# Order of copies in attention, and of transposes, gathers and scatters in the experts of a transformer layer

### What does this kernel compute?

```python
h = _layernorm(x) * (1 + ca) + sa
scores = einsum('bqgrd,bkgd->bgrqk', q, k) * scale + bias      # bias = -slope * sqrt(i - j), causal
attn = softmax(scores)
x = x + ga * (einsum('bgrqk,bkgd->bqgrd', attn, v) @ Wo.T)
h = _layernorm(x) * (1 + cb) + sb
top_scores, top_idx = top_k(h @ gate_w.T + gate_b + bias, 2)
comb = sum(one_hot(top_idx, E) * softmax(top_scores)[..., None])
hid = silu(einsum('td,ehd->teh', h, w1) + b1)
y = einsum('teh,edh->ted', hid, w2) + b2
x = x + gb * einsum('ted,te->td', y, comb)
```

### Which lines change?

In attention, ScalarE copies the transposed reciprocals at step 13 ahead of that step's block copy and exponentials, not behind them. In the experts the loop body is eight tiles in place of four; TensorE transposes the inputs two tiles ahead of the tile it turns, not one, and does so behind the turn of the hidden values; ScalarE copies in the same order. GpSimd gathers tile k + 4 in front of the scatter of tile k, not behind it; index and weight buffers are eight, the input buffers stay four. The index copy of the scatter no longer stands behind the wait for the scatter before. The wait for the last output moves from GpSimd to SP.

```diff
@@ attention, ScalarE
                     for b in range(BLOCKS):
+                        if b == 13:
+                            reciprocals(n)
                         if DRAINER[b] == "A":
                             copy(n, b)
                         if n or b:
                             after(pieces_of(n * BLOCKS + b - 1))
-                        if b == 13:
-                            reciprocals(n)
@@ experts
-    RX, RY = 4, 2
+    RX, RY, RW = 4, 2, 8
+    BODY = 8
+    LAST = ST // BODY - 1
...
+                sp.wait_ge(y_out, ST * 16)
@@ experts, TensorE
+        def ahead(n, l, by):
+            return (n, l + by) if l + by < BODY else (n + 1, l + by - BODY)
...
-                    for l in range(RX):
-                        ahead = l < RX - 1 or more
-                        after = (n, l + 1) if l < RX - 1 else (n + 1, 0)
-                        if ahead:
-                            transposes(*after)
+                    for l in range(BODY):
                         turn(n, l)
-                        if ahead:
-                            up(*after)
+                        if l < BODY - 2 or more:
+                            transposes(*ahead(n, l, 2))
+                        if l < BODY - 1 or more:
+                            up(*ahead(n, l, 1))
                         down(n, l)
@@ experts, ScalarE
-                        if ahead:
-                            input_copy(*after)
                         hidden_copy(n, l)
-                        if ahead:
-                            tanh(*after)
+                        if l < BODY - 2 or more:
+                            input_copy(*ahead(n, l, 2))
+                        if l < BODY - 1 or more:
+                            tanh(*ahead(n, l, 1))
@@ experts, VectorE
-                dve.sem_inc(y_done, RX)
@@ experts, GpSimd
                 def gather(n, l):
                     pool.wait_ge(tx_done, k + 1)
-                    pool.wait_ge(y_done, k + 1)
...
-                def add(n, l):
-                    if l or not isinstance(n, int) or n:
-                        pool.wait_ge(y_out, k * 16)
-                    nc.gpsimd.tensor_copy(goal[:, l:l + 1], slot_row[:, bass.ds(k, 1)]).then_inc(goal_done, 1)
-                    pool.wait_ge(y_done, RX + k + 1)
-                    pool.wait_ge(goal_done, k + 1)
+                def add(n, l, first):
+                    nc.gpsimd.tensor_copy(goal[:, l % RX:l % RX + 1], slot_row[:, bass.ds(k, 1)]).then_inc(goal_done, 1)
+                    pool.wait_ge(goal_done, k + 1)
+                    pool.wait_ge(y_done, k + 1)
+                    if l or not first:
+                        pool.wait_ge(y_out, k * 16)
...
-                        add(n, l)
-                        gather(n + 1, l)
+                        if l < BODY - RX or more:
+                            gather(*ahead(n, l, RX))
+                        add(n, l, first)
...
-                pool.wait_ge(y_out, ST * 16)
```

More of the change, by code:

```diff
@@ L1304, in run_experts @@
         hzt = m.sb("e_hzt", [P, 2, PADH])
-        where = m.sb("e_where", [P, RX], U32)
+        where = m.sb("e_where", [P, RW], U32)
         goal = m.sb("e_goal", [P, RX], U32)
-        weight = m.sb("e_weight", [P, RX, B * E])
+        weight = m.sb("e_weight", [P, RW, B * E])
         yb = m.sb("e_yb", [P, DM])
@@ L1330, in run_experts @@
         goal_done = m.sem("e_goal_done")
-        weight_in = [m.sem(f"weight_in{k}") for k in range(RX)]
+        weight_in = [m.sem(f"weight_in{k}") for k in range(RW)]
         bias_done = m.sem("e_bias_done")
@@ L1352, in transposes @@
                 def transposes(n, l):
-                    k = n * RX + l
-                    pe.wait_ge(x_in[l], (n + 1) * 16)
+                    k = n * BODY + l
+                    pe.wait_ge(x_in[l % RX], (n * (BODY // RX) + l // RX + 1) * 16)
                     pe.wait_ge(xtt_done, k + 1)
                     for c in range(C):
-                        last = nc.tensor.transpose(tx[l % 2][:, c, :], xt[:, l, c * P:(c + 1) * P], idn[:])
+                        last = nc.tensor.transpose(tx[l % 2][:, c, :], xt[:, l % RX, c * P:(c + 1) * P], idn[:])
                     last.then_inc(tx_done, 1)
                 def up(n, l):
-                    k = n * RX + l
+                    k = n * BODY + l
                     e = nc.tensor.value_load(tile_expert[0:1, bass.ds(k, 1)], min_val=0, max_val=E - 1)
@@ L1388, in body @@
                 def body(n, more):
-                    for l in range(RX):
-                        ahead = l < RX - 1 or more
-                        after = (n, l + 1) if l < RX - 1 else (n + 1, 0)
-                        if ahead:
-                            transposes(*after)
+                    for l in range(BODY):
                         turn(n, l)
-                        if ahead:
-                            up(*after)
+                        if l < BODY - 2 or more:
+                            transposes(*ahead(n, l, 2))
+                        if l < BODY - 1 or more:
+                            up(*ahead(n, l, 1))
                         down(n, l)
                 transposes(0, 0)
+                transposes(0, 1)
                 up(0, 0)
-                with pe.Fori(0, ST // RX - 1) as n:
+                with pe.Fori(0, LAST) as n:
                     body(n, True)
-                body(ST // RX - 1, False)
+                body(LAST, False)
             @block.scalar
@@ L1429, in body @@
                 def body(n, more):
-                    for l in range(RX):
-                        ahead = l < RX - 1 or more
-                        after = (n, l + 1) if l < RX - 1 else (n + 1, 0)
-                        if ahead:
-                            input_copy(*after)
+                    for l in range(BODY):
                         hidden_copy(n, l)
-                        if ahead:
-                            tanh(*after)
+                        if l < BODY - 2 or more:
+                            input_copy(*ahead(n, l, 2))
+                        if l < BODY - 1 or more:
+                            tanh(*ahead(n, l, 1))
                 input_copy(0, 0)
+                input_copy(0, 1)
                 tanh(0, 0)
-                with act.Fori(0, ST // RX - 1) as n:
+                with act.Fori(0, LAST) as n:
                     body(n, True)
-                body(ST // RX - 1, False)
+                body(LAST, False)
             @block.vector
@@ L1468, in hidden, with output @@
                                                    in1=z[:, l % 2, :], op0=ALU.add, op1=ALU.mult).then_inc(hz_done, 1)
-                def output(n, l):
-                    k = n * RX + l
+                def output(n, l, first):
+                    k = n * BODY + l
                     e = nc.vector.value_load(tile_expert[0:1, bass.ds(k, 1)], min_val=0, max_val=E - 1)
@@ L1483, in output @@
                                                        op1=ALU.mult).then_inc(part_done, 1)
-                    if RY <= l or not isinstance(n, int) or n:
+                    if l >= RY or not first:
                         dve.wait_ge(y_out, (k - RY + 1) * 16)
@@ L1488, in output, with body @@
                     nc.vector.tensor_tensor(ys[:, l % RY, :], part[:, 0, :], part[:, 1, :], ALU.add).then_inc(y_done, 1)
[L1490 to L1496, removed]
+                def body(n, more, first):
+                    for l in range(BODY):
+                        if l < BODY - 1 or more:
+                            hidden(*ahead(n, l, 1))
+                        output(n, l, first)
                 hidden(0, 0)
[L1499 to L1502, removed]
+                body(0, True, True)
+                with dve.Fori(1, LAST) as n:
+                    body(n, True, False)
+                body(LAST, False, False)
             @block.gpsimd
@@ L1513, in gather @@
                     apart(pool, m.passed)
-                    pool.indirect_dma_start(xt[:, l, :], None, h2_dram,
+                    pool.indirect_dma_start(xt[:, l % RX, :], None, h2_dram,
                                             bass.IndirectOffsetOnAxis(ap=where[:, l:l + 1], axis=0),
-                                            bounds_check=NT * P - 1, oob_is_err=False).then_inc(x_in[l], 16)
+                                            bounds_check=NT * P - 1, oob_is_err=False).then_inc(x_in[l % RX], 16)
                     pool.indirect_dma_start(weight[:, l, :], None, weight_dram,
@@ L1519, in gather, with body @@
                                             bounds_check=NT * P - 1, oob_is_err=False).then_inc(weight_in[l], 16)
-                def add(n, l):
-                    k = n * RX + l
-                    if l or not isinstance(n, int) or n:
+                def add(n, l, first):
+                    k = n * BODY + l
+                    nc.gpsimd.tensor_copy(goal[:, l % RX:l % RX + 1], slot_row[:, bass.ds(k, 1)]).then_inc(goal_done, 1)
```

(22 more changed lines are left out.)

### What does the profiler show before the change?

One profiled execution on the slowest core, in us unless ns is written; L12 is line 12 of the kernel. 1 busy time (PEld: TensorE's weight loads), 2 busy tenths in 40 slices (PEclk: granted clock), 3 DMA queues, 4 the chain that ended last, 5 costly groups with the idle time before them and its releaser, 6 DMA issues. The chain is left out here.

```text
span 2270.9 us, 50220 instructions
## 1 busy us (share of the span) xinstructions
PE 1934.4 (85%) x17520; PEld 1370.8 (60%) x17521; DVE 1519.5 (67%) x3313; ACT 1222.6 (54%) x2287; POOL 416.3 (18%) x556
## 2 busy tenths in 40 slices
PE   3999689899898898998989989959973799999985
PEld 1555377777777777777777777735552455554442
DVE  4554377777777777777777777747667455655553
ACT  0222388888888888888888888801114222222221
POOL 0000000000000000000000000000000566666664
PEclk7999699999999999999999999979975899999998
DMA  7543421111021211111211111046655344444443
GB/s 251 163 159 110 108 64 27 46 46 46 27 65 26 59 33 44 46 45 27 64 27 53 39 45 28 9 148 211 210 176 171 63 82 83 84 76 80 80 76 56
DMA packets 121523, 184.52 MB, mean 81 GB/s; under 512 B 20620, under 2 KB 72972, under 8 KB 118552
## 3 DMA queue, kind: packets, MB, share of 16 engines
q1 hardware_dynamic: 78072, 97.48, 15.3%
q0 software_dynamic: 22528, 46.75, 10.5%
q10 hardware_dynamic: 20736, 37.76, 4.7%
HBM read 116.63 MB, written 65.30 MB: 80 GB/s over the span
## 5 line engine op out<-in xcount | busy, mean ns | idle before, releaser
L746 PE MATMUL a_t<-a_idn,a_xs 128*128 128x128 f32 x4352 | 632.8, 277 | 76.5 <-ACT a_rt L691 72.0
L620 DVE CUSTOM_DVE_ANT_0 a_xs<-a_s,a_dist 128x1024 f32<-128x1024 f32 (+7 forms) x512 | 503.6, 988 | 253.0 <-PE a_s L721 250.0
L669 ACT ACTIVATE a_xs<-a_xs,a_mn 128x1664 f32<-128x1664 f32 (+15 forms) x512 | 613.4, 1199 | 97.2 <-DVE a_mn L620 95.1
L746 PEld LDWEIGHTS a_t<-a_idn,a_xs 128*128 128x128 f32 x4352 | 497.2, 141 | 191.5 <-ACT a_rt L691 76.3
L721 PE MATMUL a_s<-a_kp,a_qp 128*128 128x512 f32 (+3 forms) x1280 | 448.8, 416 | 51.2 <-DVE a_mn L620 32.7
L685 ACT ACTIVATE a_pt<-a_t 128x512 f32<-128x512 f32 x704 | 396.8, 587 | 134.8 <-PE a_t L746 134.1
L630 DVE COPY a_pt<-a_t 128x512 f32<-128x512 f32 x384 | 264.0, 688 | 43.1 <-PE a_t L746 42.9
L758 PE MATMUL a_o<-a_pt,v_all 128*32 128x128 f32 x8704 | 290.7, 275 | 0.0
L586 POOL COPY a_recw<-a_rec 128x256 f32<-128x256 f32 x64 | 25.7, 401 | 1376.0 <-DVE a_rec L636 1376.0
L721 PEld LDWEIGHTS a_s<-a_kp,a_qp 128*128 128x128 f32 x1280 | 205.4, 193 | 78.6 <-DVE a_mn L620 59.5
L758 PEld LDWEIGHTS a_o<-a_pt,v_all 128*32 128x32 f32 x8704 | 221.9, 109 | 49.0 <-issue 40.6
(11 more groups left out here) (145 smaller groups left out, 1786.5 us busy)
## 6 DMA issues: line engine op xcount, KB each, us to landing
a_qp<-q_dram SPq DMA_DIRECT2D x256, 128.0 KB, 3.2
p_xt<-x SPq DMA_DIRECT2D x32, 256.0 KB, 3.2
q_dram<-p_hi ACTq DMA_DIRECT2D x32, 256.0 KB, 2.5
q_dram<-p_lo ACTq DMA_DIRECT2D x32, 256.0 KB, 2.8
a_kp<-k_dram SPq DMA_DIRECT2D x32, 256.0 KB, 5.7
o_dram<-a_os POOLq DMA_DIRECT2D x128, 64.0 KB, 1.8
g_ot<-o_dram SPq DMA_DIRECT2D x32, 256.0 KB, 4.1
g_xt<-x SPq DMA_DIRECT2D x32, 256.0 KB, 2.7
```

The costliest lines, as they stand in the source:

```text
L620: nc.vector.tensor_tensor_reduce(out=xs[:, n % XR, r, row:row + b - a], in0=sp_ps[hs % 2][:, 0:b - a], in1=dst[:, off + a:off + b], scale= ...
L669: nc.scalar.activation(xs[:, n % XR, r, a:b], xs[:, n % XR, r, a:b], ACT.Exp, scale=-1.0, bias=mn[:, n % XR, r, 1 + small:2 + small], accu ...
L746: last = nc.tensor.transpose(bank(n, b)[:, r * P:(r + 1) * P], xs[:, n % XR, r, b * P:(b + 1) * P], idn[:])
```

### How fast was the old version?

| | us |
|---|---|
| three runs | 2261.59, 2275.57, 2273.05 |
| median | 2273.05 |
| the profiled execution's own time | 2272.73 |
| its span | 2270.9 |

### Did it help?

Faster: a run takes 2.8% less time than it did.

| | before | after |
|---|---|---|
| median us | 2270.07 (4 runs) | 2207.34 (4 runs, 2202.01 to 2209.74) |
| the profiled execution: time, span | 2272.73, 2270.9 | 2202.01, 2200.2 |

The kernel is faster: 0.9724 of the time before, 95% interval 0.9696 to 0.9752, or 62.7 us by the medians. The profiled execution is the fastest of its four, so the spans differ by 70.7 us.

A forecast was written before the change was run, and what follows sets the result against it. The prediction took TensorE, waiting for ScalarE's reciprocals' copy, to bound attention and a full GpSimd to bound the experts. It summed 2273 - 53 - 5 = 2215 us, between 2188 and 2245.

The forecast's parts named there:

- more than 1 us: Attention, step 13: issued first, ScalarE's copy of the transposed reciprocals comes more than 1 us earlier, removing nearly the whole wait.
- three quarters of the 70.9 us of wait: Attention: the share of TensorE's wait for the reciprocals' copy counted as gain, 53 us.
- this discount: Attention: the 0.37 us delay of step 13's copy and exponentials returns in part as waits, so only 53 us counted.
- about 1.2 us: Attention, step 13: length given to the exponential standing in front of the reciprocals' copy.
- The strongest way to slower: Attention: ScalarE's exponentials pace TensorE, 0.37 us added in 64 pairs, 24 us, giving 2297 us; slower by over 1%: 0.03.
- 5 us for the experts: Experts: GpSimd is full and keeps about 6.5 to 6.8 us per tile, so 5 us gained, not 34.
- a gather round that moves into the start: Experts' start: one gather round moves to where GpSimd waits for the first output; part of the 5 us.
- the last wait's move to SP: Experts' end: the last wait moves to SP; part of the 5 us.
- The upside of 20 us: Experts: about 20 us more if GpSimd's copies are held up less at the new phase.

### Why was the prediction right, and where its sizes were off?

**The main cause.** ScalarE's copy of the transposed reciprocals frees the PSUM bank that TensorE needs two steps later. It stood behind a block copy (0.59 us) and an exponential (0.39 to 1.15 us in 63 of the 64 pairs of query blocks, none in one); put first, it ends in time in most pairs. Its end came 3.5 us after the transposition that it reads before the change and 2.2 us after (medians), 1.3 us earlier, as the prediction's "more than 1 us" had it. The change in attention alone made the kernel 65.3 us faster (2274.44 to 2209.17 us), and TensorE's wait for that copy fell from 72.0 to 10.0 us. With the copy half way back, behind the block copy alone, the wait rose by 16.4 us and the kernel by 16 us. Wait and time move nearly one for one: TensorE paces attention, and is busy for 270 of 300 us there before and 285 of 300 after.

**Attention: the mechanism was right, the term too small.** The prediction took three quarters of the 70.9 us of wait, 53 us, on the ground that the 0.37 us by which the block copy and the exponentials come later would return in part as waits. With the change in attention alone the gain was 65 us, and 10.0 us of the wait stayed. The step that failed is this discount: TensorE's wait for VectorE's minima stayed at 29.0 us, and its wait for block copies of ScalarE at 2.4 us. ScalarE had the room: before, it waited for TensorE's transpositions for 130.4 us in attention, after for 77.4 us. That the delay was taken out of this idle time is read from these rows. Less weighty, the prediction put the exponential in front of the copy at about 1.2 us, which is the mean of all of attention's exponentials; those that stood there were shorter, as said above.

**The strongest way to slower, attention paced by ScalarE, was wrong.** It gave 2297 us. Had ScalarE set the pace, less waiting of TensorE would have changed nothing; instead the kernel's time followed the place of the copy in both runs that moved it alone, 65 us faster at the front and 16 us less so behind the block copy.

**Experts: little came of the 34 us, as predicted, and GpSimd is the reason.** The prediction counted 5 us for the experts in place of TensorE's 34 us of wait. With the experts' change alone the kernel took 2270.78 against 2274.44 us, although TensorE's 34.0 us of wait for the inputs' copy was gone. The prediction read from the timeline that GpSimd's round of two copies, two gathers and one scatter runs without a gap that another engine causes. With the 72 gathers of routing weights left out, which takes 1.31 us from each of GpSimd's rounds, the changed kernel went from 2207.34 to 2154.20 us. The pace fell by only 0.73 us per tile, from 6.62 to 5.89 us, because TensorE was then busy for 99.2 to 99.9 of every 100 us. On the kernel before the same removal brought 15.5 us: there TensorE's chain with its wait, 6.46 us per tile, had lain level with GpSimd in 42 of 71 steps already, and held the pace in 69 of 71 without the gathers. The removal takes the gathers' transfers away with their instructions. Relief of the other transfers does not explain the gain: without the weight gathers the inputs' gathers of the changed kernel landed 3.8 us after their start (median), against 3.5 us with them, and the scatters 4.8 against 4.9 us.

**Two reasons inside the experts' 5 us were poor.** The prediction counted on a gather round that moves into the start. The first scatter comes 28.2 us after the first index copy, against 23.6 before: 4.6 us later. TensorE's list now has the second tile's transposition in front of the first up product, and the second gather has to land first, so that product starts 9.5 in place of 6.7 us after the index copy. Most of the rest is TensorE's clock: the second tile's up product took 4.05 us at a granted clock of 0.64 (1711.6 to 1715.6 us, a mean of its two levels, 1.2 and 2.4 GHz), where before it took 2.63 us at 1.00 (1776.8 to 1779.4 us). From first to last scatter the gain is 1.3 us (471.0 to 469.7). What made the sum positive is the tail from the start of the last scatter to the end, 13.7 to 8.1 us. The prediction laid that on the last wait's move to SP; with only that wait put back the tail was 11.6 us and the time 2206.86 against 2207.34 us, so the move is no shown gain, and what shortened the rest of the tail stays open.

**The upside of 20 us did not come.** The prediction allowed 20 us more if GpSimd's copies were held up less at the new phase. Behind the first ones, which run ahead of the first scatter, GpSimd's copies of the gathers' indices took 979 ns on average, against 931 before: they were held up a little more.

**The total.** 53 + 5 us were counted, 65 + 4 us measured one part at a time, and 63 us together by the first comparison, with an interval of 56 to 69 us; 2207.34 us lies 8 us under the 2215 forecast and inside the range of 2188 to 2245. Summed from the parts as measured, 2273 - 65 - 4, the forecast would have been 2204 us: the discount in attention, 12 us too large, is what put it high.

### What carries over to other kernels?

On the engine that paces a stage, take the longest wait for another engine, and look at what stands in that engine's list in front of the piece that is waited for; if the piece's input was ready before theirs, moving it to the front returned nearly the whole wait here (62 of 72 us), where the other engine had idle time to absorb the shift. Take the length of what stands in front from the timeline at that place, not from the mean of its group. Where two engines run at almost the same pace (here 6.46 and 6.63 us per tile), a wait taken from one of them buys next to nothing until the other is relieved too, so fill both rounds in from the timeline before counting it. And a deeper look-ahead in an in-order list costs at the start: its extra load had to land before the first useful product, 2.8 us later here.

### What did the runs show of the hardware?

GpSimd's index copy of one column takes 0.19 us alone, and up to 1.26 us in the loop. Part of that is the scatter in front of it. The rest ends with VectorE's instructions that read two SBUF tiles. A timeline of the kernel before, 2041 to 2045 us, where VectorE's instructions at L1480 start first and end at 2044.00, as the copy does at 2044.03:

```profile
2042.59 1.41 DVE L1480 SCALAR_TENSOR_TENSOR e_part<-e_yb,e_weight,rows_bc 128x512 f32<-128x512 f32 x2 [0.22 <-DVE e_yb L1474]
2042.77 1.26 POOL L1511 COPY e_where<-slot_token 128x1 uint32 x1
```

and at 2000.8 to 2004 us, where the scatter has ended at 2002.48 and VectorE starts only at 2002.49, so the copy is over at 2002.68:

```profile
2001.97 0.71 POOL L1511 COPY e_where<-slot_token 128x1 uint32 x1
2002.49 1.41 DVE L1480 SCALAR_TENSOR_TENSOR e_part<-e_yb,e_weight,rows_bc 128x512 f32<-128x512 f32 x2 [0.22 <-DVE e_yb L1474]
```

That is up to 0.55 us of a 6.6 us round. No run here changes VectorE's operands, so the link is read from the times alone. The Trainium skill, page "SBUF — State Buffer", section "SBUF: two separate sides", says that the shared port pair of GpSimd and VectorE is an exclusive lock, taken also by a VectorE operation with two SBUF inputs against a GpSimd operation that reads SBUF; by that rule, the trace agrees.

An indirect transfer of 128 rows of 2 KB (256 KB) lands 3.4 us after its start as a gather (median of the inputs' gathers before) and 4.9 us as an accumulating scatter (median of 72 after). Each scatter waits for the one before. In the run without the weight gathers the landing took 4.8 us and the next scatter started 0.9 us behind it at the least, so as an estimate from these two such a chain needs about 5.7 us per tile, close under the 5.89 us that the run measured. The Trainium skill, page "DMA: Bandwidth & Descriptors", section "Anatomy of one DMA — SWDGE (gpsimd) path", fits 2.0 us plus bytes over 436e3, which as an estimate gives 2.6 us for 256 KB; both of these indirect transfers took longer here, and the measurement decides.
